# A new order of the first turn's steps on ScalarE, VectorE and TensorE in an adaLN, state-space mixer and feed-forward block

### What does this kernel compute?

```
mod = (silu(c) @ wmod).reshape(2, 6, 1, 512)          # six sections: shift, scale, gate, twice
h = layernorm(x) * (1 + ca) + sa                      # x: 2 x 2048 x 512
zxbcdt = h @ W_in.T                                   # z 1024, xBC 1280, dt 16
dt = softplus(dt_raw + dt_bias)
xBC = silu(causal_conv4(xBC) + b_conv)                # 10 tiles of 128 channels
y = scan(X, dt * -exp(A_log), B, C) + Dp * X          # chunked, with exp of running sums
y = rmsnorm(y * silu(z)) * norm_w @ W_out.T
x = x + ga * y
h = layernorm(x) * (1 + cb) + sb
x = x + gb * down(silu(gate(h)) * up(h))              # int32 weights, widened in the kernel
```

### Which lines change?

In the prologue the second section of the modulation is multiplied before the columns of the first are turned, and VectorE normalises the first tokens before it reads those columns. On TensorE the parameters are transposed ahead of the first projection, and the steps of the first turn are put in another order: among others the gate rows come ahead of the four z projections and the transposes of the next turn's tokens ahead of the last two. On ScalarE and VectorE the first turn's lists are put in another order too. No step is added or left out; no function but these five changes.

```diff
--- before.py
+++ after.py
@@ -255,8 +255,8 @@
     def vector(self, dve, stats, norm, split_h):
 
         stats()
+        norm()
         self.vectors(dve, 0)
-        norm()
         self.vectors(dve, 1)
         self.low(dve, 0)
         split_h()
@@ -306,9 +306,9 @@
 
         pe.wait_ge(self.silu_c_done, 1)
         self.section(pe, 0)
+        self.section(pe, 1)
         pe.wait_ge(self.const_step, 6)
         self.turn_cols(pe, 0)
-        self.section(pe, 1)
         transpose_ln()
         self.turn_cols(pe, 1)
         pe.wait_ge(self.win_low, 1)
@@ -790,55 +790,55 @@
         def first():
 
             n, b = 0, 0
+            setup.exp_A(act)
+            setup.high(act, 2)
             evac_zdt(n, b, 0)
-            setup.high(act, 2)
+            setup.high(act, 3)
             evac_zdt(n, b, 1)
-            setup.exp_A(act)
-            setup.high(act, 3)
-            setup.high(act, 4)
             act.wait_ge(setup.param_read, 2)
             evac_tile(n, b, 0)
             evac_tile(n, b, 1)
+            evac_tile(n, b, 2)
             exp_dt(n)
+            setup.high(act, 4)
+            silu_q(n, b)
+            setup.read_mod(act, 2)
+            silu_tile(n, b, 0)
             setup.high(act, 5)
-            setup.read_mod(act, 2)
-            evac_tile(n, b, 2)
-            silu_tile(n, b, 0)
-            silu_tile(n, b, 1)
             setup.read_mod(act, 3)
             evac_tile(n, b, 3)
             evac_tile(n, b, 4)
             evac_tile(n, b, 5)
+            silu_tile(n, b, 1)
+            setup.read_mod(act, 4)
             evac_tile(n, b, 6)
+            silu_tile(n, b, 2)
+            silu_tile(n, b, 3)
             evac_tile(n, b, 7)
             evac_tile(n, b, 8)
+            silu_tile(n, b, 4)
+            setup.read_mod(act, 5)
             widen(n, 0)
-            setup.read_mod(act, 4)
-            silu_tile(n, b, 2)
-            setup.read_mod(act, 5)
-            silu_tile(n, b, 3)
             evac_tile(n, b, 9)
+            silu_tile(n, b, 5)
+            setup.wout_scale(act)
             silu_z(n, 0)
-            silu_q(n, b)
-            silu_tile(n, b, 4)
             setup.wout_hi(act)
+            setup.read_gate_row(act, 0)
+            silu_tile(n, b, 6)
+            silu_z(n, 1)
             measure(n, 0)
-            silu_tile(n, b, 5)
-            silu_z(n, 1)
-            setup.wout_scale(act)
-            silu_tile(n, b, 6)
+            silu_tile(n, b, 7)
             evac_ln(after(n), 1 - b, n)
-            setup.read_gate_row(act, 0)
-            silu_tile(n, b, 7)
-            widen_second(n)
             silu_z(n, 2)
             silu_tile(n, b, 8)
+            silu_z(n, 3)
             silu_tile(n, b, 9)
+            exp_decay(n, 0, 0)
+            widen_second(n)
+            exp_decay(n, 0, 1)
             setup.read_gate_row(act, 1)
-            silu_z(n, 3)
             exp_sums(n)
-            exp_decay(n, 0, 0)
-            exp_decay(n, 0, 1)
             exp_decay(n, 1, 0)
             exp_decay(n, 1, 1)
             measure_second(n)
@@ -1176,73 +1176,73 @@
             setup.low(dve, 2)
             dve.wait_ge(setup.row_in, 16 * setup.ROWS)
             dt_first(n, b)
+            setup.minus_A(dve)
             setup.low(dve, 3)
             dve.wait_ge(setup.const_step, 9)
             conv(n, b, 0, 0)
             conv(n, b, 0, 1)
             conv(n, b, 0, 2)
-            setup.minus_A(dve)
+            softplus(n, 0)
+            conv(n, b, 2, 0)
             conv(n, b, 1, 0)
+            conv(n, b, 2, 1)
             conv(n, b, 1, 1)
+            softplus(n, 1)
             conv(n, b, 1, 2)
+            conv(n, b, 2, 2)
+            softplus(n, 2)
             setup.gate(dve, 2)
+            softplus(n, 3)
             setup.low(dve, 4)
             setup.low(dve, 5)
-            softplus(n, 0)
-            softplus(n, 1)
-            softplus(n, 2)
-            softplus(n, 3)
+            conv(n, b, 3, 0)
             softplus(n, 4)
             softplus(n, 5)
+            conv(n, b, 3, 1)
             softplus(n, 6)
+            conv(n, b, 4, 0)
             softplus(n, 7)
+            setup.vectors(dve, 3)
             softplus(n, 8)
             softplus(n, 9)
             softplus(n, 10)
             softplus(n, 11)
             softplus(n, 12)
             softplus(n, 13)
+            conv(n, b, 4, 1)
             softplus(n, 14)
-            conv(n, b, 2, 0)
-            conv(n, b, 2, 1)
-            conv(n, b, 2, 2)
-            conv(n, b, 3, 0)
-            conv(n, b, 3, 1)
+            conv(n, b, 4, 2)
             conv(n, b, 3, 2)
-            setup.vectors(dve, 3)
-            conv(n, b, 4, 0)
-            conv(n, b, 4, 1)
-            conv(n, b, 4, 2)
             conv(n, b, 5, 0)
+            conv(n, b, 6, 0)
+            sums(n)
             conv(n, b, 5, 1)
-            conv(n, b, 5, 2)
-            sums(n)
-            conv(n, b, 6, 0)
             conv(n, b, 6, 1)
             conv(n, b, 6, 2)
+            conv(n, b, 5, 2)
             conv(n, b, 7, 0)
+            stats(after(n), 0)
+            setup.spread(dve)
+            stats(after(n), 1)
+            conv(n, b, 8, 0)
             conv(n, b, 7, 1)
             conv(n, b, 7, 2)
-            stats(after(n), 0)
-            stats(after(n), 1)
             setup.vectors(dve, 4)
+            conv(n, b, 9, 0)
+            conv(n, b, 8, 1)
             norm(after(n), n, 0)
-            conv(n, b, 8, 0)
-            conv(n, b, 8, 1)
+            conv(n, b, 9, 1)
+            norm(after(n), n, 1)
+            setup.gate(dve, 5)
+            conv(n, b, 9, 2)
             conv(n, b, 8, 2)
-            conv(n, b, 9, 0)
-            conv(n, b, 9, 1)
-            conv(n, b, 9, 2)
-            setup.gate(dve, 5)
+            tails(n, b)
             setup.scale_gate(dve)
-            setup.spread(dve)
-            norm(after(n), n, 1)
             diff(n, 0, 0)
             diff(n, 0, 1)
             diff(n, 1, 0)
             diff(n, 1, 1)
             split_h(after(n), n, 0)
-            tails(n, b)
             setup.wout_lo(dve)
             split_h(after(n), n, 1)
 
@@ -1594,37 +1594,37 @@
         def first():
 
             n, b = 0, 0
+            setup.turn_params(pe)
             project_zdt(n, 0)
             project_zdt(n, 1)
             pe.wait_ge(setup.win_low, 2)
             project_tile(n, 0)
-            setup.turn_params(pe)
             project_tile(n, 1)
+            project_tile(n, 2)
             setup.section(pe, 2)
-            project_tile(n, 2)
             setup.section(pe, 3)
             setup.turn_cols(pe, 2)
             project_tile(n, 3)
-            setup.section(pe, 4)
             project_tile(n, 4)
             setup.turn_cols(pe, 3)
+            setup.section(pe, 4)
             pe.wait_ge(setup.win_low, 3)
             project_tile(n, 5)
             project_tile(n, 6)
+            cumulate(n)
             project_tile(n, 7)
-            cumulate(n)
             project_tile(n, 8)
             setup.section(pe, 5)
+            project_tile(n, 9)
             setup.turn_cols(pe, 4)
-            project_tile(n, 9)
+            setup.gate_rows(pe)
+            setup.turn_cols(pe, 5)
             pe.wait_ge(setup.win_low, len(setup.stage))
             project_z(n, 0)
-            setup.turn_cols(pe, 5)
             project_z(n, 1)
+            transpose_ln(after(n), n)
             project_z(n, 2)
-            setup.gate_rows(pe)
             project_z(n, 3)
-            transpose_ln(after(n), n)
 
         def turn(n, b):
             u = before(n)
```

### Where does the old version spend its time?

How to read it: one execution, slowest core, us unless ns; L and a number is a source line. 1 busy time by engine, 2 the same in 40 slices (tenths; PEclk the granted TensorE clock), 3 DMA queues, 4 the chain that set the end, 5 groups by cost and what they waited for, 6 DMA issues and landing times.

```text
span 1483.6 us, 23344 instructions
## 1 busy us (share of the span) xinstructions
PE 1459.3 (98%) x8345; PEld 1196.4 (81%) x8345; DVE 1121.4 (76%) x2521; ACT 637.6 (43%) x1300; POOL 294.3 (20%) x335
## 2 busy tenths in 40 slices
PE   7899999999999999999999999989999999999998
PEld 3688887887887888878878878778888888888887
DVE  4888898898898898988988988965646465464642
ACT  5555565475465565654754655522112021120210
POOL 1012223213212222222132123122111101101011
PEclk9999999999999999999999999999999999999999
DMA  9403213212222132132122221802201202012010
GB/s 328 144 29 129 87 44 125 83 51 93 93 86 93 40 125 93 36 136 93 44 106 74 79 94 61 296 28 86 72 22 64 86 7 79 22 65 85 8 50 30
DMA packets 56401, 124.86 MB, mean 84 GB/s; under 512 B 6438, under 2 KB 10066, under 8 KB 52188
## 3 DMA queue, kind: packets, MB, share of 16 engines
q1 hardware_dynamic: 55744, 123.27, 23.3%
q10 hardware_dynamic: 540, 0.07, 0.0%
HBM read 97.62 MB, written 25.69 MB: 83 GB/s over the span
## 4 chain that ended last, share of the span: by engine, by line
PE 91%; issue 4%; DVE 1%; POOL 1%; DMA 1%; ACT 1%; POOLq 0%; SPq 0%; DVEq 0%
PE bank L1443 28%; PE bank L2029 18%; PE bank L2059 9%; PE bank L1542 7%; PE bank L1591 7%; PE bank L1589 6%; PE bank L1532 4%; PE bank L1554 4%; PE bank L1509 2%; PE bank L1569 2%; PE bank L325 2%; PE bank L1433 1%; PE bank L2010 1%; PE bank L1481 1%; POOL ff_x_resid L1856 1%
## 5 line engine op out<-in xcount | busy, mean ns | idle before, releaser
L1864 ACT ACTIVATE silu_gate<-bank,params 128x512 f32<-128x512 f32 (+1 forms) x99 | 63.5, 642 | 367.3 <-PE bank L2029 346.4
L987 DVE SCALAR_TENSOR_TENSOR xBC<-conv_in,wconv,xBC 128x256 f32<-128x256 f32 x480 | 211.9, 474 | 3.4 <-ACT xBC L697 0.4
L1936 DVE SCALAR_TENSOR_TENSOR hidden<-bank,params,silu_gate 128x512 f32<-128x512 f32 (+1 forms) x99 | 68.3, 690 | 125.4 <-PE bank L2029 124.1
L1542 PEld LDWEIGHTS bank<-X,decay 128*128 128x128 f32 x1024 | 123.1, 192 | 22.8 <-issue 19.4
L2059 PE MATMUL bank<-W_down,hidden_high 128*128 128x512 f32 x374 | 139.1, 390 | 0.0
L606 POOL TENSOR_TENSOR X_D<-X,Drow 128x1024 f32<-128x1024 f32 x32 | 61.9, 1934 | 364.1 <-ACT X_D L781 324.5
L2029 PE MATMUL bank<-ff_h_high,W_gate 128*128 128x512 f32 (+1 forms) x352 | 132.3, 380 | 0.0
L2029 PE MATMUL bank<-ff_h_high,W_up 128*128 128x512 f32 (+1 forms) x352 | 131.1, 377 | 0.4 <-DVE hidden L1936 0.4
L2029 PE MATMUL bank<-ff_h_low,W_gate 128*128 128x512 f32 (+1 forms) x352 | 131.0, 376 | 0.0
L2029 PE MATMUL bank<-ff_h_low,W_up 128*128 128x512 f32 (+1 forms) x352 | 131.0, 376 | 0.0
L2059 PE MATMUL bank<-W_down,hidden_low 128*128 128x512 f32 x330 | 128.5, 389 | 0.0
(11 more groups left out here) (196 smaller groups left out, 3283.4 us busy)
## 6 DMA issues: line engine op xcount, KB each, us to landing
decay<-sums_scratch SPq DMA_DIRECT2D x32, 1024.0 KB, 4.8
wq_rows<-wqT SPq DMA_DIRECT2D x33, 256.0 KB, 4.0
widened_scratch<-wq_rows SPq DMA_DIRECT2D x33, 256.0 KB, 2.3
x_tile<-x SPq DMA_DIRECT2D x32, 256.0 KB, 3.2
x_resid<-x SPq DMA_DIRECT2D x32, 256.0 KB, 3.1
x_scratch<-x_resid SPq DMA_DIRECT2D x32, 256.0 KB, 2.4
ff_x_resid<-x_scratch SPq DMA_DIRECT2D x32, 256.0 KB, 4.6
out<-ff_x_resid SPq DMA_DIRECT2D x32, 256.0 KB, 2.0
```

What stands on the lines that cost most here:

```text
L987: nc.vector.scalar_tensor_tensor(A.xc[b][:, m, :], A.raw[:, m, j:j + SC], A.wconv[:, m, j:j + 1], A.xc[b][:, m, :], ALU.mult, ALU.add).the ...
L1542: mm = nc.tensor.matmul(ydiag[:, h * HD:(h + 1) * HD], A.L[c][:, g, :], A.X[:, g * HD:(g + 1) * HD], start=True, stop=True)
L1864: self.nc.scalar.activation(B.sg[m % 2][:, 0:size], self.gates[m % 2][:, 0:size], ACT.Silu, scale=self.T.sgate[:, m:m + 1]).then_inc(self. ...
L1936: nc.vector.scalar_tensor_tensor(hid, self.ups[m % 2][:, 0:size], self.T.sup[:, m:m + 1], B.sg[m % 2][:, 0:size], ALU.mult, ALU.mult).then ...
```

### How long did it take before?

| | before |
|---|---|
| median of 3 runs | 1485.34 us |
| profiled execution | 1485.38 us, span 1483.6 us |
| TensorE busy | 1459.3 us (98%) |
| VectorE busy | 1121.4 us (76%) |
| ScalarE busy | 637.6 us (43%) |
| TensorE in the chain that ended last | 91% of the span |
| TensorE busy in 60 to 70 us, 70 to 80 us | 9.62 us, 6.39 us |
| granted clock in 20 to 30 us, 70 to 80 us | 0.83, 0.66 (1.00 in all other tens of the first 100 us) |

### What was expected?

The prediction took TensorE, 98% busy, to bound the kernel; about 1.1 us early, 3 to 3.5 us at the first turn's end including that, and 0.5 to 1 us of clock made about 4 us: 1481.5 us, range 1478.8 to 1484.3.

### Faster or slower?

Change in run time: -0.22%.

The changed kernel takes 1482.57 us, the median of 13 runs (1481.03 to 1484.35), against 1485.66 us of the kernel before in the same comparison (1485.05 to 1486.63). The ratio is 0.9978 with a 95% interval of 0.9969 to 0.9986: 3.1 to 3.3 us faster. The profiled execution took 1482.02 us.

What follows compares the result with a forecast made beforehand.

Steps and rivals of the forecast that it cites:

- TensorE's line bounds the kernel, and only its two long waits matter: Whole kernel: TensorE is 98% busy; only shortening its 3.5 and 4.0 us waits, or moving work into them, brings gain.
- About 0.8 us from the second section ahead of the first columns: Prologue: the second section no longer waits for the first's copy, removing about 0.8 us idle before the first column turn.
- Another 0.8 us from the parameters' transposes in the hole, 1.1 us in all at the third tile: Before the first projection: transposes fill the 3.5 us hole, saving 0.8 us; about 1.1 of 1.6 us counted at third tile.
- The last silu at about 70 us, the 4.0 us wait down to about 2 us, 3 to 3.5 us gained: First turn's end: earlier transposes and scaling bring the last silu from 73.5 to about 70 us, gaining 3 to 3.5 us.
- The second gate row falls behind the last silu: First turn's end on ScalarE: the second widening and second gate row, 0.64 and 0.62 us, move behind the last silu.
- Another 0.5 to 1 us from a shorter stretch at the lower clock: Behind the last silu's wait: a shorter hole may spare up to 2 us of slow clock, of which perhaps 0.5 to 1.
- The way to a slower time, new holes where the lists block each other: Blocking lists make new 4 to 5 us holes that eat the gain: 1486.5 us; slower by over 0.2% given 0.07.

### Why was the prediction right in its direction, and somewhat too large?

The forecast was 1481.5 us, between 1478.8 and 1484.3 us, faster by about 4 us. Measured were 1482.57 us and 3.1 us of gain. The direction and the size of the main term were right; two terms were too large, and one step read the kernel before wrongly.

**The main cause.** The end of the first turn is set by a busy stretch on ScalarE, from the silu of the first z projection to the silu of the last tile, for which TensorE's second turn waits. The change shortened it from 12.8 to 8.3 us, mainly by two moves that need each other: the 2.46 us scaling of the output weights goes into idle time ahead of the stretch, and the next tokens' transposes come two projections earlier on TensorE. In the kernel before, the transposes' move alone gave a ratio of 0.9992 (0.9982 to 1.0001), the scaling's alone 0.9998 (0.9989 to 1.0008), and both together 0.9971 (0.9959 to 0.9982), 4.4 us, at least as much as the whole change (0.9978). In the trace of that kernel 0.7 of the 4.4 us came ahead of both moves and is chance. With the scaling alone, ScalarE stood idle for 2.62 us until TensorE, which still did the transposes last, had them done; with the transposes alone, ScalarE still had 2.46 us more to do. Putting the scaling back in the changed kernel raised the time from 1482.57 to 1484.32 us. Beside the 2.46 us, a second widening (0.52 us), the silu of z's first columns (0.52 us), two silus of tiles (0.61 us) and 0.55 us of idle time left the stretch, and a silu of z (0.27 us) came in. It starts 1.44 us later (62.30 instead of 60.86 us): the gate rows' matmuls (1.98 us) and the sixth column turn (0.34 us) now stand ahead of the first z projection, on a line that was 0.86 us ahead. So 4.5 us shorter and 1.4 us later make the 3.0 us by which the second turn's first matmul comes earlier.

**TensorE's line bounds the kernel, and only its two long waits matter.** Right for the kernel before. There, TensorE waited 3.5 us ahead of the first projection and 4.0 us for the last silu; after, 1.5 and 1.1 us with work between, and 1.8 us. Behind the seam between the turns both traces run alike: the first scan matmuls with 64 columns start at 82.32 and 79.25 us, 3.1 us apart, and the medians differ by 3.1 us.

**About 0.8 us from the second section ahead of the first columns.** Not shown. The first projection did begin 0.89 us earlier (21.19 to 20.30 us), but with the old prologue in the changed kernel it began at 20.61 us, and the time was 1482.30 us, not above the 1482.57 us. Four kernels whose steps up to there are those of before began it anywhere from 20.62 to 21.21 us, and the three with the new prologue at 20.30 to 20.39 us, so up to 0.6 us of the 0.89 us can be the spread of single traces. Part of the idle time was not recovered, since the second section then waits 0.40 us for its own data.

**Another 0.8 us from the parameters' transposes in the hole, 1.1 us in all at the third tile.** Their move took them out of the stream, but the projections behind the hole ran longer at the lower clock: 36 matmuls of the first three projections took 6.1 us before, and the first 24 alone took 5.6 us after. At the end of the second of the next two sections the changed kernel was 0.86 us ahead (37.51 against 38.37 us), where 1.1 us was forecast. The longer slow stretch is not the transposes' doing: it also came in a kernel with the parameters in their old place, and in three others with them in the hole it was shorter.

**The last silu at about 70 us, the 4.0 us wait down to about 2 us, 3 to 3.5 us gained.** Right: the last silu ended at 70.5 us, the wait was 1.8 us, and the second turn's first matmul came 3.04 us earlier (73.61 to 70.57 us). One reading in it was off: ScalarE was called busy without a break from 65 us on, but it idled 0.55 us ahead of 69.22 us, waiting for the transposes.

**The second gate row falls behind the last silu.** This step failed. In the kernel before it stood behind the last silu already, at 73.43 us. What the change did was to put it behind the first two exponentials, at 74.25 us, and the first scan matmul of the second turn needs it: a new wait of 0.75 us. The second widening did leave the stretch, but came to stand in front of that gate row.

**Another 0.5 to 1 us from a shorter stretch at the lower clock.** In the traced execution it did not come, and this is where the forecast's surplus lies. From the second turn's first matmul to the first 64-column matmuls it took 8.71 us before and 8.68 us after: the somewhat better clock (0.83 instead of 0.66 in 70 to 80 us) was eaten by the wait for the gate row. With that copy put first, the stretch took 7.58 us and the kernel 1480.40 us, 2.2 us less than the change as made. So a gain was there to be had, and one badly placed 0.49 us step gave it back; in that trace the clock also stayed at 1.00 behind the hole, which is not shown to be the step's doing, while all five executions were faster than every one of the changed kernel's thirteen. The other executions say that some of the clock's share did come: the mean granted clock was 0.995 or 0.996 in every execution of the kernel before for which it is on record (28 and 14), and 0.996 to 0.999 in the thirteen of the changed kernel. How much of the 3.1 us that makes up, no run separates.

**The way to a slower time, new holes where the lists block each other.** One such hole came, of 0.75 us and not of 4 to 5 us.

What the other moves of the change are worth is left open: with the scaling put back the changed kernel still had a ratio of 0.9990 (0.9981 to 1.0000), some 1.5 us that the early transposes, the early start, the silus moved out of the stretch and the new order on VectorE, which no run tried by itself, share.

### What carries over to other kernels?

When the end of a stage is set by an engine that is only 43% busy over the whole span, look for the stretch in which it is busy without a break, ask for each step in it whether it could go into the idle time ahead of it, and look at once for the input that the stretch then waits for: here two moves of which neither could be told from nothing (0.9992 and 0.9998) brought 4.4 us together. Behind the last needed result, put the steps in the order in which the next stage asks for them; here a copy of 0.5 us put behind two exponentials cost 2.2 us. By the chain of the changed kernel, what is saved on the bound engine ahead of such a stretch counts only as far as the stretch starts earlier; the run with the old prologue was too close to show it. And when two single traces are compared, look first at a place where both kernels have done the same steps.

### What did the runs show of the hardware that was not expected?

The time that TensorE spends at the lower of its two clock levels (1.2 instead of 2.4 GHz) behind a hole differs from one trace to the next with nearly the same steps around it. The stretch from 20 to 30 us, with the hole ahead of the first projection, in the kernel before and in the changed one (busy us by engine, granted clock, DMA share, GB/s), with the stretch from 70 to 80 us below each:

```profile
20.00:30.00 10.00, 8.81 (x54) 8.22 (x55) 6.74 (x8) 7.77 (x8) 0.13 (x1) 0.83 1.06 383
70.00:80.00 10.00, 6.39 (x27) 5.25 (x28) 7.25 (x14) 9.97 (x18) 0.00 (x0) 0.66 0.35 107
```

```profile
20.00:30.00 10.00, 9.70 (x57) 9.70 (x58) 9.18 (x12) 8.20 (x11) 0.50 (x2) 0.68 1.06 383
70.00:80.00 10.00, 8.68 (x48) 7.41 (x48) 7.94 (x12) 9.02 (x16) 1.45 (x1) 0.83 0.39 133
```

The kernel before with the transposes moved at 62 us had the same steps up to 60 us as the kernel before, and yet a granted clock of 0.67 in 20 to 30 us: its first projections went at the lower level from 20.64 to 26.2 us, those of the kernel before from 21.19 to about 24 us. Four matmuls of 272 columns take 0.91 us from start to start at the lower level and 0.51 us at the higher, so three groups more cost 1.2 us. The Trainium skill says ("TensorE: Matmul & The Clock Gate", "Part 1: The HAM clock gate") that the number of matmuls at the lower level at a kernel's start varies from run to run of one kernel; these traces show the same behind a hole further on.

Behind the hole at the seam it is alike. After 1.8 us of waiting the clock was lowered at once in the changed kernel, about 1.3 us later in the changed kernel with the prologue of before, and not at all in the one with the gate row first. In the one trace with 0.7 us of waiting it was not lowered; in the four with 2.7 to 4.2 us it was. The same trace of the kernel before with early transposes also had a clock of 0.98 in the stretch from 900 to 1000 us, where the others have 1.00; from its first 64-column matmuls to its end it took 1402.8 us instead of 1401.3 us. Two single traces that differ by a microsecond say little; the place in the trace where the difference arises, and the medians, say more.

What the clock is worth can be seen within one kernel. Of the ten executions of the kernel before with the transposes early, two had a mean granted clock of 0.999 and took 1482.60 and 1482.95 us, near the changed kernel's time; the other eight had 0.995 or 0.996 and took 1483.82 to 1485.84 us. With the scaling put back in the changed kernel, six executions at 0.998 took 1483.46 to 1484.43 us and four at 0.995 took 1484.91 to 1485.71 us. So executions of one kernel that differ in their mean clock can lie up to 3 us apart, as much as the whole change, and a difference of this size is read from the medians of several executions with their mean clocks beside them.
